# Another way of routing the tokens, other banks for its results, and the shared result taken out of PSUM by ScalarE and GpSimd

## The diff under test

The mask of the chosen experts comes from a replacement of the six largest scores by a marker (two filler values take the last places of the eight), in place of an index search, a one-hot compare and a reduction. The position product gives a code of 64 * position + expert + 1, and the six codes of a token are its six largest, from which position and expert are taken apart by rounding. The compare with the expert numbers, `choices`, comes after that. Positions and overflow have a bank other than the gate products, and the table is built turned round, by 12 products of 192 columns in place of 24 of 128. TensorE does overflow and slots one step later, behind the second down product. In the loop ScalarE copies the down product to SBUF and GpSimd adds it to the residual; the last two sequences are still added by VectorE. ScalarE makes the token numbers, in place of GpSimd.

```diff
-WKV_STEPS, ROUTE_STEPS = 3, 21
+WKV_STEPS, ROUTE_STEPS = 3, 22
+STAY, GONE = -3.0, -4.0
+ROUND = 12582912.0
...
-        pos = G[:, P:P + NT * EXP].rearrange("p (t e) -> p t e", t=NT)
-        ovf_ps = G[:, 2 * P:3 * P]
-        TAB = [psum[6], psum[7]]
+        pos = psum[7][:, 0:NT * EXP].rearrange("p (t e) -> p t e", t=NT)
+        ovf_ps = psum[7][:, P:2 * P]
+        TAB = psum[6][:, 0:CAP]
+        ids = T[0][:, P:2 * P].rearrange("p (h e) -> p h e", h=2)
...
-            def token_numbers(j):
-                pool.wait_ge(S["route_step"], ROUTE_STEPS * j + 13)
-                if any_yet(j):
-                    pool.wait_ge(S["tab_done"], j)
-                hold(pool)
-                for t in range(NT):
-                    nc.gpsimd.tensor_scalar(val1h[:, t, :, 0:EXP], eq6[:, t], pid1[:, :], None, ALU.mult)
-                    r = nc.gpsimd.tensor_scalar(val1h[:, t, :, EXP:2 * EXP], eq6[:, t], tileno[:, t:t + 1], None, ALU.mult)
-                r.then_inc(S["val_done"], 1)
-                pool.wait_ge(S["val_done"], j + 1)
-                hold(pool)
-                nc.gpsimd.tensor_scalar(tileno[:, :], tileno[:, :], float(NT), None, ALU.add).then_inc(S["tile_step"], 1)
+            def add_y(j, t):
+                pool.wait_ge(S["y_copied"], NT * j + t + 1)
+                xt = xall[:, bass.ds(NT * j + t, 1), :].rearrange("p a d -> p (a d)")
+                nc.gpsimd.tensor_tensor(xt, xt, yrow, ALU.add).then_inc(S["y_evac"], 1)
...
+                if has_two_before(i):
+                    add_y(i - 2, 0)
                 if some:
                     split(i - 1, 0)
+                if has_two_before(i):
+                    add_y(i - 2, 1)
+                if some:
                     split(i - 1, 1)
                 norm(mv2, rstd2, shift2, "stat2", "rstd2_ready", i, 2 * i + 1 if is_last(i) else 2 * i + 2)
                 if some:
-                    token_numbers(i - 1)
...
+            def take_y(j, t):
+                act.wait_ge(S["down_done"], NT * j + t + 1)
+                act.wait_ge(S["zero_out"], 96)
+                if any_yet(NT * j + t):
+                    act.wait_ge(S["y_evac"], NT * j + t)
+                nc.scalar.activation(yrow, DN[:, :], ACT.Copy).then_inc(S["y_copied"], 1)
...
+            def token_numbers(j):
+                act.wait_ge(S["route_step"], ROUTE_STEPS * j + 20)
+                if any_yet(j):
+                    act.wait_ge(S["tab_done"], j)
+                for t in range(NT):
+                    nc.scalar.activation(val1h[:, t, :, 0:EXP], eq6[:, t], ACT.Identity, scale=pid1[:, :])
+                    r = nc.scalar.activation(val1h[:, t, :, EXP:2 * EXP], eq6[:, t], ACT.Identity,
+                                             scale=tileno[:, bass.ds(NT * j + t, 1)])
+                r.then_inc(S["val_done"], 1)
...
+                if has_two_before(i):
+                    token_numbers(i - 2)
                 act.wait_ge(S["d3_ready"], i + 1)
                 if any_yet(i):
                     act.wait_ge(S["y_tr"], i)
                 nc.scalar.activation(e1[:, :, :], d3[:, :, :], ACT.Exp).then_inc(S["x_ready"], 1)
+                if has_two_before(i):
+                    take_y(i - 2, 0)
                 if not last:
                     if any_yet(16 * i):
                         act.wait_ge(S["h_out"], 16 * i)
...
                     silu(i - 1, 0)
                 if not last:
                     evac_k(i + 1)
+                if has_two_before(i):
+                    take_y(i - 2, 1)
+                    overflow(i - 2)
...
                 c.then_inc(S["hT_ready"], 1)
-                if some:
-                    overflow(i - 1)
                 for h in range(2):
...
             silu(BATCH - 1, 0)
+            overflow(BATCH - 2)
             for m in range(1, 4):
                 silu(BATCH - 1, m)
+                if m == 2:
+                    token_numbers(BATCH - 1)
                 split(BATCH - 1, m - 1)
             overflow(BATCH - 1)
...
             def take_y(j, t):
                 dve.wait_ge(S["down_done"], NT * j + t + 1)
                 xt = xall[:, bass.ds(NT * j + t, 1), :].rearrange("p a d -> p (a d)")
-                V.tensor_tensor(xt, xt, DN[:, :], ALU.add).then_inc(S["y_evac"], 1)
+                V.tensor_tensor(xt, xt, DN[:, :], ALU.add).then_inc(S["y_last"], 1)
...
-            def where(j):
+            def bounds(j):
                 dve.wait_ge(S["route_step"], ROUTE_STEPS * j + 10)
+                V.tensor_copy(v8[:, :, TOPK:8], tmp[:, :, EXP:EXP + 2]).then_inc(S["route_step"], 1)
+            def taken(j):
+                dve.wait_ge(S["route_step"], ROUTE_STEPS * j + 11)
                 hold(dve)
                 for t in range(NT):
-                    r = V.max_index(i8[:, t, :], v8[:, t, :], tmp[:, t, :])
+                    r = V.match_replace(out=left[:, t, :], in_to_replace=v8[:, t, :], in_values=tmp[:, t, :], imm_value=GONE)
                 r.then_inc(S["route_step"], 1)
-            def where_float(j):
-                dve.wait_ge(S["route_step"], ROUTE_STEPS * j + 11)
-                V.tensor_copy(i6[:, :, :], i8[:, :, 0:TOPK]).then_inc(S["route_step"], 1)
+            def chosen(j):
+                dve.wait_ge(S["route_step"], ROUTE_STEPS * j + 12)
+                V.tensor_scalar(maskb[:, :, :], left[:, :, 0:EXP], STAY, None, ALU.is_lt).then_inc(S["mask_ready"], 1)
+            def gate_weights(j):
+                if any_yet(16 * j):
+                    dve.wait_ge(S["gw_out"], 16 * j)
+                dve.wait_ge(S["route_step"], ROUTE_STEPS * j + 12)
+                V.scalar_tensor_tensor(gw[:, :, :], left[:, :, 0:EXP], STAY, tmp[:, :, 0:EXP], ALU.is_lt, ALU.mult).then_inc(S["gw_ready"], 1)
+            def last_token(j, t):
+                dve.wait_ge(S["route_step"], ROUTE_STEPS * j + 12 + t)
+                dve.wait_ge(S["mask_ready"], j + 1)
+                V.scalar_tensor_tensor(lastt[:, 0:EXP], maskb[:, t, :], tokid[:, bass.ds(NT * j + t, 1)], lastt[:, 0:EXP],
+                                       ALU.mult, ALU.max).then_inc(S["route_step"], 1)
+            def codes(j):
+                dve.wait_ge(S["pos_done"], j + 1)
+                V.tensor_tensor(code[:, :, :], pos, maskb[:, :, :], ALU.mult).then_inc(S["route_step"], 1)
+            def chosen_codes(j):
+                dve.wait_ge(S["route_step"], ROUTE_STEPS * j + 15)
+                hold(dve)
+                for t in range(NT):
+                    r = V.max(c8[:, t, :], code[:, t, :])
+                r.then_inc(S["route_step"], 1)
+            def code_parts(j):
+                dve.wait_ge(S["route_step"], ROUTE_STEPS * j + 16)
+                V.tensor_scalar(posel[:, :, :], c8[:, :, 0:TOPK], -(EXP + 1) / 2.0, 1.0 / EXP, ALU.add, ALU.mult).then_inc(S["route_step"], 1)
+                dve.wait_ge(S["route_step"], ROUTE_STEPS * j + 17)
+                V.tensor_scalar(posel[:, :, :], posel[:, :, :], ROUND, -ROUND, ALU.add, ALU.add).then_inc(S["route_step"], 1)
+                dve.wait_ge(S["route_step"], ROUTE_STEPS * j + 18)
+                V.scalar_tensor_tensor(i6[:, :, :], posel[:, :, :], -float(EXP), c8[:, :, 0:TOPK], ALU.mult, ALU.add).then_inc(S["route_step"], 1)
             def choices(j):
-                dve.wait_ge(S["route_step"], ROUTE_STEPS * j + 12)
+                dve.wait_ge(S["route_step"], ROUTE_STEPS * j + 19)
                 if any_yet(j):
                     dve.wait_ge(S["val_done"], j)
                 for t in range(NT):
...
                                         i6[:, t, :].unsqueeze(2).to_broadcast([P, TOPK, EXP]), ALU.is_equal)
                 r.then_inc(S["route_step"], 1)
-            def chosen(j):
-                dve.wait_ge(S["route_step"], ROUTE_STEPS * j + 13)
-                V.tensor_reduce(mask[:, :, :], eq6[:].rearrange("p t j e -> p t e j"), AX.X, ALU.add).then_inc(S["route_step"], 1)
-            def gate_weights(j):
-                dve.wait_ge(S["route_step"], ROUTE_STEPS * j + 14)
-                V.tensor_copy(maskb[:, :, :], mask[:, :, :]).then_inc(S["mask_ready"], 1)
-                if any_yet(16 * j):
-                    dve.wait_ge(S["gw_out"], 16 * j)
-                V.tensor_tensor(gw[:, :, :], mask[:, :, :], tmp[:, :, :], ALU.mult).then_inc(S["gw_ready"], 1)
-            def last_token(j, t):
-                dve.wait_ge(S["route_step"], ROUTE_STEPS * j + 14 + t)
-                V.scalar_tensor_tensor(lastt[:, 0:EXP], mask[:, t, :], tokid[:, t:t + 1], lastt[:, 0:EXP], ALU.mult, ALU.max).then_inc(S["route_step"], 1)
-            def position_products(j):
-                dve.wait_ge(S["zero_out"], 96)
-                dve.wait_ge(S["pos_done"], j + 1)
-                for t in range(NT):
-                    r = V.tensor_tensor(pe6[:, t], eq6[:, t], pos[:, t, :].unsqueeze(1).to_broadcast([P, TOPK, EXP]), ALU.mult)
-                r.then_inc(S["route_step"], 1)
-            def positions(j):
```

(148 more changed lines are left out.)

10 lines of the change are left out of this document (3 added, 7 removed).

## The computation

```python
x = x + wkv(time_decay, time_first, layernorm(x), ctx)            # scan over 256 tokens
h = layernorm(x)
scores = softmax(h @ gate.T)                                      # 64 experts in 8 groups
gmask  = groups whose largest score is among the 3 largest
topk_w, topk_i = top_k(where(gmask, scores, 0), 6)
pos  = number of earlier choices of the same expert               # order of tokens
slot = expert * 192 + minimum(pos, 191)
buf[slot] = h[token]                                              # the last writer wins
out  = (silu(buf @ Wg.T) * (buf @ Wu.T)) @ Wd.T                   # 64 experts, 192 slots, 352 hidden
y    = sum(out[slot] * topk_w)
shared = (silu(h @ Sg.T) * (h @ Su.T)) @ Sd.T                     # 704 hidden
x = x + y + shared
```

## The kernel as it stood

| | us |
|---|---|
| median of 3 runs | 1164.49 (1162.45 to 1165.27) |
| profiled execution, its own time | 1165.93 |
| its span | 1164.3 |
| its front, up to the first expert product of the chain | 408.7 |
| one repeated step of the front | 44.4 |

### Profiler output for the unedited kernel

One profiled execution on the slowest core, in us unless ns is written; L12 is line 12 of the kernel. 1 busy time (PEld: TensorE's weight loads), 2 busy tenths in 40 slices (PEclk: granted clock), 3 DMA queues, 4 the chain that ended last, 5 costly groups with the idle time before them and its releaser, 6 DMA issues.

```text
span 1164.3 us, 19837 instructions
## 1 busy us (share of the span) xinstructions
PE 1023.6 (88%) x6227; PEld 939.6 (81%) x6227; DVE 927.0 (80%) x1433; ACT 710.8 (61%) x1103; POOL 569.8 (49%) x649
## 2 busy tenths in 40 slices
PE   0467697697699889999999999999999999999965
PEld 0366686686688789999999999999999999999942
DVE  6899989989987568878878878878878888887733
ACT  2644434444433258778778778878878877877720
POOL 5544525525514424555555555465555466466340
PEclk9988898898999989999999999999999999999987
DMA  8202112212112568999999999999999999999639
GB/s 291 69 25 73 57 36 74 74 36 56 56 19 89 194 213 253 285 270 271 270 272 273 271 278 263 278 273 265 267 282 269 268 279 268 269 271 274 146 53 310
DMA packets 83323, 228.26 MB, mean 196 GB/s; under 512 B 11232, under 2 KB 11360, under 8 KB 83168
## 3 DMA queue, kind: packets, MB, share of 16 engines
q1 hardware_dynamic: 58688, 168.85, 43.7%
q0 software_dynamic: 24608, 59.08, 23.2%
HBM read 188.22 MB, written 39.67 MB: 196 GB/s over the span
## 4 chain that ended last, share of the span: by engine, by line
PE 79%; DVE 11%; issue 3%; ACT 3%; POOL 2%; DMA 1%; DVEq 0%; SPq 0%; POOLq 0%; ACTq 0%
PE bank L1476 21%; PE bank L1489 14%; PE bank L1518 11%; PE bank L1520 8%; PE bank L1358 6%; PE bank L1346 6%; PE bank L1466 2%; PE bank L1422 2%; DVE pp L1014 1%; PE bank L1557 1%; PE bank L1498 1%; PE bank L1467 1%; DVE d L1019 1%; DVE mask L965 1%; PE bank L1385 1%
## 5 line engine op out<-in xcount | busy, mean ns | idle before, releaser
L555 POOL DMA_INDIRECT y_rows<-rows,si x128 | 224.5, 1754 | 290.9 <-issue 214.7
L1476 PE MATMUL bank<-whi_gu,xp 128*128 128x352 f32 x1024 | 262.0, 328 | 0.0
L1149 DVE TENSOR_TENSOR wlo_gu<-raw_gu,whi_gu 128x1408 fp32r<-128x1408 f32 x126 | 203.9, 1619 | 31.3 <-ACT whi_gu L706 31.3
L1476 PEld LDWEIGHTS bank<-whi_gu,xp 128*128 128x128 f32 x1024 | 181.2, 189 | 0.0
L706 ACT ACTIVATE whi_gu<-raw_gu 128x1408 fp32r<-128x1408 f32 x126 | 170.2, 1376 | 0.8
L1489 PE MATMUL bank<-whi_gu,xp 128*128 128x352 f32 x512 | 166.1, 327 | 3.0 <-DVE xp L1232 3.0
L1489 PE MATMUL bank<-wlo_gu,xp 128*128 128x352 f32 x512 | 165.8, 325 | 0.0
L1476 PE MATMUL bank<-wlo_gu,xp 128*128 128x352 f32 x512 | 165.4, 323 | 0.0
L1518 PE MATMUL bank<-whi_d,hp 128*128 128x512 f32 (+1 forms) x384 | 156.6, 408 | 2.1 <-DVE rows L1270 2.1
L541 POOL DMA_INDIRECT xg<-hx_rows,gi x96 | 104.3, 1087 | 49.8 <-POOL gi L537 29.2
L1346 PE MATMUL bank<-hT_hi,sgu_hi 128*128 128x256 f32 (+1 forms) x384 | 113.3, 295 | 9.5 <-DVE th L847 8.9
(11 more groups left out here) (211 smaller groups left out, 2542.6 us busy)
## 6 DMA issues: line engine op xcount, KB each, us to landing
raw_gu<-in_wgu SPq DMA_DIRECT2D x126, 704.0 KB, 5.6
raw_d<-in_wd SPq DMA_DIRECT2D x64, 512.0 KB, 4.3
raw_d<-in_wd SPq DMA_DIRECT2D x64, 192.0 KB, 5.5
xall<-in_x SPq DMA_DIRECT2D x8, 512.0 KB, 3.8
v<-in_ctxv SPq DMA_DIRECT2D x8, 512.0 KB, 3.3
xall<-in_ctxt POOLq DMA_DIRECT2D x8, 512.0 KB, 5.7
hx_rows<-kn SPq DMA_DIRECT2D x8, 512.0 KB, 2.8
y_rows<-xall SPq DMA_DIRECT2D x8, 512.0 KB, 3.0
```

The costliest lines, as they stand in the source:

```text
L555: pool.indirect_dma_start(out=y_dram[:, :], out_offset=bass.IndirectOffsetOnAxis(ap=si[s][h][:, :], axis=0), in_=from_rows, in_offset=None ...
L1149: V.tensor_tensor(wlo_gu[s][:, n * k:n * (k + 1), :], raw_of(e, s)[:, n * k:n * (k + 1), :], whi_gu[s][:, n * k:n * (k + 1), :].bitcast(F3 ...
L1476: r = mm(GA[:, q, 0:M], part_a(xp[of], P, k, s, half), w[s][:, k, q * M:(q + 1) * M], start=(k == 0 and n == 0), stop=(k == DC - 1 and n = ...
```

## A guess before measuring

One loop through TensorE and VectorE closes the front step: 4.9 us a step, 24.5 over five, 20.5 after mutual waiting, plus 5 to 6 from first step and front's end; 26 us fewer, 1138.5 us, range 1127 to 1151.

## On the chip

Faster: a run takes 2.2% less time than it did.

The kernel after takes 1137.16 us (median of four runs, 1136.43 to 1139.81) against 1163.8 us before (four runs): ratio 0.9775, 95% interval 0.9754 to 0.9796, faster by 26.6 us.

What follows compares the result with a forecast made beforehand.

Steps and rivals of the forecast that it cites:

- What sets the step: Repeated front step: no engine is full; one loop through TensorE and VectorE closes it, gate products 19.4 us after turning y.
- The overflow out of the way: Ahead of the gate products: without the overflow's transpose they wait for hT, ready at 273.7, 2.1 us fewer.
- The shorter routing: Ahead of VectorE's product: mask reduction of 1.58 becomes a compare of about 0.3, iota compares (about 1.0) go behind; 2.3 us.
- The table's half as many products: TensorE in the front step: table products fall from 24 to 12, about 0.5 us less a step.
- VectorE about 5 us fewer, just keeping pace: VectorE in the front step: y additions, mask and other routing make about 5 us fewer, keeping pace at about 39.5.
- The move of y: VectorE's balance in the front step: both additions of y go, 1.4 us busy and 2.0 idle ahead of them.
- Waiting for each other: Five loop steps: VectorE and TensorE, nearly even, wait for each other about 0.8 us a step, cutting 24.5 to 20.5.
- First step and end of the front: Outside the five loop steps: the first step and the front's end give 5 to 6 us more.
- The other side, ScalarE: ScalarE's copies and token numbers add 3.5 us a step, some 8 at the front's end: 1168 us; slower 0.06.

## Looking back

### Why the prediction was right

The prediction was 1138.5 us, 26 us fewer; measured were 1137.16 us and 26.6 fewer.

**What sets the step.** It held that no engine is full in the repeated front step, and that one chain closes it: TensorE turns y (transposes the recurrence's output), VectorE subtracts, routes and prepares the next recurrence, and only then come the gate products, behind the transpose of the overflow. The main cause of the gain is that this chain became shorter, and the number for it is the stretch from turning y to the gate products: 20.47 us before, 15.97 after. The period of a step went from 44.63 to 40.19 us with it, and five steps make 22.2 of the 26.6 us.

**The overflow out of the way, 2.1 us a step.** With TensorE's part of the change alone in the kernel before (banks, the overflow one step later, the table by half as many products) the stretch fell to 18.37 us, 2.10 fewer, and the kernel took 1156.66 us, 8.2 fewer. With the overflow alone put back ahead of the gate products in the kernel after, the stretch grew by 2.6 us and the kernel took 1155.32 us. This term was right in mechanism and in size.

**The shorter routing, 2.3 us a step.** The stretch of 18.37 us became 15.97, 2.40 fewer, once the mask came from one compare of 0.22 us in place of a reduction of 1.58 and the compares with the expert numbers had gone behind. With all of the change but the move of y the kernel took 1142.8 us, 13.9 fewer than with TensorE's part alone. Those 13.9 us also hold the token numbers' move to ScalarE and the table's products one step later; neither was tried by itself, so how the 13.9 us divide is open. A reduction of 1.2 us that nothing uses, added to the kernel after ahead of the mask, lengthened the stretch by 1.00 us and the kernel to 1145.59 us.

**The table's half as many products, 0.5 us a step.** This term did not come out. The products did fall from 1.47 to 0.99 us, but the part of the period from the gate products to the next turning of y did not: 24.16 us before, 24.22 after. The clock took it, and the prediction had no term for the clock in the front. The down products in that part are the same 36 in both kernels and take longer in the kernel after. Their time over the five steps, with the mean of a step, before and then after:

```profile
sum 120.81, PE 49.59 PEld 37.93; mean PE 9.92 PEld 7.59
```

```profile
sum 121.10, PE 52.84 PEld 40.30; mean PE 10.57 PEld 8.06
```

That is 0.65 us a step more for the same work. In both kernels the granted clock is at 0.50, the lower of its two levels (1.2 of 2.4 GHz), after TensorE has sat idle or nearly so ahead of the gate products, and stays there for some microseconds of full work. Busy times and clock in that stretch, the kernel before and then after (sixth column behind the length: the granted clock):

```profile
275.81:281.50 5.69, 5.69 (x22) 5.21 (x23) 5.69 (x17) 4.73 (x13) 2.83 (x3) 0.50 0.33 45
```

```profile
134.44:143.20 8.76, 8.76 (x29) 7.60 (x30) 8.66 (x27) 5.43 (x15) 3.35 (x3) 0.50 0.36 62
254.89:262.40 7.51, 7.51 (x28) 6.45 (x29) 7.41 (x27) 4.20 (x11) 2.11 (x3) 0.56 0.42 70
```

In these steps TensorE worked 5.7 us at the low level behind the start of the gate products before, and nearly 9 and about 6.5 us after. The Trainium skill (TensorE: Matmul & The Clock Gate, "What's actually happening") has two levels, the lower the default, and a watch on activity that does not start anew with the work, so that the moment of the rise depends on where the work lands. The traces agree in kind: with TensorE's part of the change alone the second part of the period went 24.8, 23.8, 24.8, 23.8 us in turn, with the same work in each step.

**VectorE about 5 us fewer, just keeping pace.** Keeping pace was right: in the five steps of the kernel after TensorE waited for VectorE ahead of turning y only once, for 0.3 us. The 5 us lumped work and waiting together. Measured in a step, VectorE's busy time fell by 2.0 us (40.2 to 38.2) and its idle time by 2.4. The removed work is about 4.4 us (1.4 of additions of y, 1.4 of mask, 0.6 of the token counter, 0.8 of the position part and the rest in casts), but some 2.4 us came back, on balance, in passes that became longer. This the prediction did not have. The cause is shown for one of them, 0.9 us: the subtraction behind the scans took 2.11 us in place of 1.23 while GpSimd added y, and it is 1.23 again with y back on VectorE. The Trainium skill (SBUF — State Buffer, "Who interferes with whom") says that a VectorE instruction with two SBUF inputs contends with a GpSimd instruction that reads SBUF. The trace agrees: both have two such inputs, and GpSimd's addition beside the subtraction took 2.28 us, its next one 1.28.

**The move of y.** The prediction gave it a part in VectorE's balance and no term of its own in the chain. Alone in the kernel before it changed nothing in the time (1164.47 us, ratio 0.9994, 0.9983 to 1.0004): the stretch from turning y to the gate products fell by 0.57 us and the down products behind it took 0.53 us more at the lower clock. Taken back out of the kernel after it cost some 4 us (1142.8 us; the intervals of the two ratios just touch). There TensorE waited for VectorE in two of five steps, which explains 1.7 us; the rest is unexplained. So the part of the change that moves y is its smallest.

**Waiting for each other, 0.8 us a step.** Forecast were 4.1 us a step net of this deduction, measured 4.4. The deduction was about twice too high, and what it stood for hardly happened. TensorE's waits for VectorE ahead of turning y, over all five steps of the kernel after (us in total, times, longest):

```profile
PE bank L1448 <- DVE e L1117: 0.3, 1, 0.3
```

The loss came from the clock instead, the 0.65 us a step on the down products. That a deduction for waiting stood in the sum where the clock took a like amount was luck.

**First step and end of the front, 5 to 6 us.** They gave 2.9. The stretch from turning y to the gate products fell by 3.4 us in the step ahead of the five repeated ones and by 0.6 in the last; the last part from the gate products to turning y rose by 0.8, and from the last gate products to the first expert product it took 50.7 us in place of 50.5. There the chain before ran mostly through TensorE's own products. In the kernel after the last table products wait for VectorE's codes, compares and one-hot rows, which end at 357.9 us, and the work taken off VectorE gains nothing. This miss of about 3 us and the loop's 1.7 us too little nearly cancel in the sum, which is luck too; the expert stage gave 1.0 us by the profiles.

**The other side, ScalarE.** The strongest way to a slower kernel was that ScalarE's new copies and token numbers would delay each step. ScalarE got 3.6 us of them a step, as estimated, and in the chain none of it shows: between the end of VectorE's product and the gate products stand the same split, table load and copies, 2.9 us.

### What to carry to other kernels

Where several engines in lockstep are each some 80 to 90% busy, follow one step round from an instruction to its own next turn and ask what stands last ahead of it. A small result that is needed late, here a transpose of 0.1 to 0.5 us, can hold up the step when its place in the queue ties it to the next stage (its place alone did so here, in a bank of its own; a shared bank by itself was not tried). Work taken out of that stretch shortened it by its whole length, here 2.1 and 2.4 us. Work on the same engine elsewhere counts only once the first loop has become as short as the engine's own: of the two additions taken off VectorE in the kernel before only the one inside the stretch shortened it (by 0.57 us), while in the kernel after a reduction of 1.2 us placed outside the stretch cost 0.8 us a step. What a shorter stretch is worth in time also depends on the clock behind it, which took 0.5 to 0.7 us a step back here. And the time that an engine waits for an answer to its own last result is the answer's latency, not slack.

### What the runs showed of the hardware

- The granted clock can give back or take a whole microsecond in a step of 40 us with the same work: with the overflow moved, the new banks and the shorter table alone, the time from the gate products to the next turning of y alternated between 24.8 and 23.8 us. In the kernel after, a saving of 0.5 us of TensorE behind an idle stretch was taken back whole.
- Tiny GpSimd operations took several times as long in places where VectorE was busy beside them. The four operations of a normalisation on 128 x 2 took 2.08, 0.19, 0.72 and 0.19 us in a step before, where VectorE sat idle beside the last three, and 2.08, 1.22, 2.71 and 0.78 us after, beside scans and products. GpSimd's chain was 3.6 us longer there and had the room. That VectorE is the cause was not tried by itself.
